# Values step per batch, order of the first loads, and the queue of the emptying copies in a one-core decoder layer

## The diff under test

Self-attention has one `pv` step for each batch. It makes both pairs' products, in two column ranges of `pv_bank`, and is followed by one `o_hi` and one `o_lo`. SyncE loads x tile 1 behind the first two weight pieces, then the four small loads, and x tiles 2 and 3 between the later pieces. The emptying copies are issued by ScalarE behind `o_hi` of batches 1 to 13. The list of steps is a new one; its beginning is shown.

```diff
 STEPS = """
-xT.0 xT_hi.0 bias.s.0 xT_lo.0 xT.1 xT_hi.1 xT_lo.1 xT.2 bias.s.1 xT_hi.2 xT_lo.2 xT.3 w_hi.0 bias.s.2 xT_hi.3
-w_lo_v.0 w_hi.1 check.2 xT_lo.3 bias.s.3 w_lo_v.1 check.3 w_hi.2 v.0 check.4 qk.0 w_lo_v.2 check.5 v_out.0 check.6
...
+check.2 check.3 xT.0 check.4 xT_hi.0 bias.s.0 xT_lo.0 check.5 w_hi.0 xT.1 check.6 w_hi.1 w_lo_v.0 bias.s.1 xT_hi.1
+w_lo_v.1 check.7 cT.0 cT_hi.0 c_load.2 xT_lo.1 check.8 cT_lo.0 v.0 check.9 v.1 v_out.0 w_hi.2 check.10 qk.0 v_out.1
+w_lo_v.2 check.11 xT.2 qk_out.0 check.12 w_hi.3 bias.s.2 rot.0 xT_hi.2 w_lo_p.3 w_hi.4 xT_lo.2 cT.1 rot_sum.0
...
+def product(pair):
+    return ("pv",) + ((pair[0], pair[1], 1) if pair[0] == "s" else tuple(pair[:3]))
...
                 for k in range(2):
                     load_piece(k)
+                load_x(1)
+                for dst, src in (
+                    (qkv_bias[:, :], qkv_b.rearrange("(o n) -> o n", o=1).broadcast_to([TT, 3 * D])), (rotary[:, :, :].rearrange("p j w -> p (j w)"), c_rotary),
+                    (own[:, :], c_own), (out_bias[:, :], out_b.rearrange("(o n) -> o n", o=1).broadcast_to([TT, D])),
+                ):
+                    sp.dma_start(dst, src).then_inc(small_in, 16)
                 load_c(0)
+                load_x(2)
                 load_piece(2)
                 for k in (3, 4):
                     load_piece(k)
                 load_c(1)
+                load_x(3)
...
                     elif kind == "c_load":
                         load_c(n)
-                        if n >= 4:
-                            for j in ((0, 1) if n == 4 else (n - 3,)):
-                                empty(j)
...
                 act.dma_start(ident[:, :], c_ident).then_inc(ident_in, 16)
-                for dst, src in (
-                    (qkv_bias[:, :], qkv_b.rearrange("(o n) -> o n", o=1).broadcast_to([TT, 3 * D])), (rotary[:, :, :].rearrange("p j w -> p (j w)"), c_rotary), (own[:, :], c_own),
-                    (out_bias[:, :], out_b.rearrange("(o n) -> o n", o=1).broadcast_to([TT, D])),
-                ):
-                    act.dma_start(dst, src).then_inc(small_in, 16)
-                for t in range(1, XS):
-                    act.dma_start(xs[:, t, :], x.rearrange("b t d -> (b t) d")[TT * t:TT * (t + 1), :]).then_inc(x_in[t], 16)
+                def empty(j):
+                    chunk = rows.rearrange("(e j r) w -> e j (r w)", e=NE + 1, r=P)[:, j, :]
+                    act.dma_start(chunk, c_empty.rearrange("(o r) w -> o (r w)", o=1).broadcast_to([NE + 1, P * ROW])).then_inc(emptied[j // 2], 16)
...
                             if side == "s":
-                                i = act.copy(oS[0][:, c, to], pv_bank[:, t])
+                                i = act.copy(oS[0][:, :, to], pv_bank[:, 0:2 * T].rearrange("p (q t) -> p q t", q=2)[:, :, t])
...
                         o_high.mark(i, step)
+                        if side == "s" and c == 1 and 1 <= b <= CAP // P:
+                            empty(b - 1)
...
                     elif kind == "pv":
                         _, side, b, c = step
-                        p = pair_place[step[1:]]
-                        k = [unit_place[step[1:] + (u,)] % SLOTS for u in range(2)]
-                        for u in range(2):
-                            wait(*copy_of(step[1:] + (u,)))
+                        mine = [(side, b, q) for q in range(2)] if side == "s" else [(side, b, c)]
+                        p = pair_place[mine[0]]
+                        k = {pair[2]: [unit_place[pair + (u,)] % SLOTS for u in range(2)] for pair in mine}
+                        for pair in mine:
+                            for u in range(2):
+                                wait(*copy_of(pair + (u,)))
                         if p:
-                            wait(*o_low.at(("o_lo",) + pairs[p - 1]))
+                            wait(*o_low.at(("o_lo",) + product(pairs[p - 1])[1:]))
                         wait(*taken(("v", b) if side == "s" else ("V", b, c)))
                         if side == "s":
-                            for h in range(2):
-                                for half in range(KC):
-                                    for u in range(2):
-                                        head = half * P // HD + 2 * (2 * c + u) + h
-                                        r, w = 32 * (2 * half + u), (half * 2 + h) * T
-                                        i = pe.matmul(pv_bank[r:r + 32, 0:T], vS[:, b % 2, head, :], probsT[:, k[u], w:w + T],
-                                                      start=(h == 0), stop=(h == 1), skip_group_check=True)
+                            for q in range(2):
+                                for h in range(2):
+                                    for half in range(KC):
+                                        for u in range(2):
+                                            head = half * P // HD + 2 * (2 * q + u) + h
+                                            r, w = 32 * (2 * half + u), (half * 2 + h) * T
+                                            i = pe.matmul(pv_bank[r:r + 32, q * T:(q + 1) * T], vS[:, b % 2, head, :], probsT[:, k[q][u], w:w + T],
+                                                          start=(h == 0), stop=(h == 1), skip_group_check=True)
```

More of the change, by code:

```diff
@@ L87 @@
[L87 to L106, removed]
@@ L137 @@
[L137 to L141, removed]
@@ new lines @@
+w_lo_v.1 check.7 cT.0 cT_hi.0 c_load.2 xT_lo.1 check.8 cT_lo.0 v.0 check.9 v.1 v_out.0 w_hi.2 check.10 qk.0 v_out.1
+w_lo_v.2 check.11 xT.2 qk_out.0 check.12 w_hi.3 bias.s.2 rot.0 xT_hi.2 w_lo_p.3 w_hi.4 xT_lo.2 cT.1 rot_sum.0
+c_load.3 cT_hi.1 w_lo_v.4 qk.1 check.13 cT_lo.1 check.14 qkT.0 qk_out.1 qkT_out_a.0 check.15 K.0.0 rot.1 keys_p.0
+w_hi.5 xT.3 K_out_v.0.0 bias.s.3 scores.s.0.0 xT_hi.3 rot_sum.1 w_lo_p.5 K.0.1 xT_lo.3 max.s.0.0.0 max.s.0.0.1
+w_hi.6 max.s.0.1.0 qkT.1 K_out_v.0.1 exp.s.0.0.0 w_lo_p.6 qkT_out_v.1 qk.2 max.s.0.1.1 late.0 keys_v.1 K.0.2
@@ new lines @@
+rot_sum.3 norm.s.1.0.1 o_hi.s.0.1 v.2 inv.s.1.1 V_out.1.1 norm.s.1.1.0 o_lo.s.0.1 turn.s.1.0.0 v_out.2 scores.s.2.0
+norm.s.1.1.1 copy_a.s.1.0.0 turn.s.1.0.1 max.s.2.0.0 qkT.3 copy_a.s.1.0.1 max.s.2.0.1 cT.2 exp.s.2.0.0 max.s.2.1.0
+turn.s.1.1.0 c_load.4 qkT_out_v.3 copy_v.s.1.1.0 cT.3 exp.s.2.0.1 keys_p.3 c_load.5 keys_v.4 turn.s.1.1.1
+max.s.2.1.1 exp.s.2.1.0 copy_v.s.1.1.1 inv.s.2.0 pv.s.1.1 norm.s.2.0.0 exp.s.2.1.1 norm.s.2.0.1 turn.s.2.0.0
+copy_v.s.2.0.0 o_hi.s.1.1 cT_hi.2 inv.s.2.1 turn.s.2.0.1 o_lo.s.1.1 cT_hi.3 norm.s.2.1.0 cT_lo.2 copy_a.s.2.0.1
@@ new lines @@
+cT_lo.3 out.0 norm.s.2.1.1 v.3 added.s.0 stats.s.0 turn.s.2.1.0 scores.s.3.0 copy_a.s.2.1.0 v_out.3 rstd.s.0
+turn.s.2.1.1 max.s.3.0.0 K.1.0 copy_a.s.2.1.1 max.s.3.0.1 exp.s.3.0.0 max.s.3.1.0 ln.s.0 pv.s.2.1 K_out_v.1.0
+exp.s.3.0.1 x_load.4 yT.0 max.s.3.1.1 v.4 bias.x.0 yT_out_v.0 o_hi.s.2.1 K.1.1 inv.s.3.0 exp.s.3.1.0 v_out.4
+norm.s.3.0.0 o_lo.s.2.1 norm.s.3.0.1 out.1 exp.s.3.1.1 K_out_v.1.1 turn.s.3.0.0 added.s.1 K.1.2 copy_v.s.3.0.0
+stats.s.1 turn.s.3.0.1 inv.s.3.1 K_out_a.1.2 rstd.s.1 xT.4 copy_v.s.3.0.1 scores.s.4.0 xT_hi.4 norm.s.3.1.0 ln.s.1
@@ new lines @@
+K.1.3 max.s.4.0.0 norm.s.3.1.1 x_load.5 max.s.4.0.1 exp.s.4.0.0 max.s.4.1.0 bias.s.4 turn.s.3.1.0 xT_lo.4
+max.s.4.1.1 yT.1 copy_a.s.3.1.0 bias.x.1 yT_out_v.1 exp.s.4.0.1 turn.s.3.1.1 K_out_v.1.3 Q.0.0 copy_v.s.3.1.1
+exp.s.4.1.0 inv.s.4.0 norm.s.4.0.0 pv.s.3.1 Q_out_v.0.0 norm.s.4.0.1 exp.s.4.1.1 turn.s.4.0.0 v.5 copy_v.s.4.0.0
+o_hi.s.3.1 inv.s.4.1 Q.0.1 v_out.5 norm.s.4.1.0 o_lo.s.3.1 norm.s.4.1.1 turn.s.4.0.1 Q_out_a.0.1 out.2
+copy_v.s.4.0.1 Q.0.2 added.s.2 stats.s.2 rstd.s.2 qk.4 Q_out_a.0.2 ln.s.2 x_load.6 yT.2 qk_out.4 turn.s.4.1.0
@@ new lines @@
+bias.x.2 scores.x.0.0 copy_a.s.4.1.0 rot.4 turn.s.4.1.1 Q.0.3 copy_a.s.4.1.1 max.x.0.0.0 max.x.0.0.1 exp.x.0.0.0
+rot_sum.4 pv.s.4.1 yT_out_v.2 Q_out_a.0.3 qkT.4 o_hi.s.4.1 xT.5 exp.x.0.0.1 qkT_out_v.4 scores.x.0.1 bias.s.5
+o_lo.s.4.1 keys_v.5 xT_hi.5 out.3 mask.2 max.x.0.1.0 scores.x.1.0 added.s.3 exp.x.0.1.0 inv.x.0.0 xT_lo.5
+norm.x.0.0.0 stats.s.3 v.6 norm.x.0.0.1 max.x.0.1.1 turn.x.0.0.0 v_out.6 qk.5 rstd.s.3 exp.x.0.1.1 copy_v.x.0.0.0
+max.x.1.0.0 ln.s.3 turn.x.0.0.1 exp.x.1.0.0 scores.x.1.1 inv.x.0.1 copy_v.x.0.0.1 x_load.7 norm.x.0.1.0 max.x.1.0.1
@@ new lines @@
+Q.1.2 exp.s.5.1.0 inv.s.5.0 norm.s.5.0.0 norm.s.5.0.1 o_hi.x.1.0 turn.x.1.1.1 o_lo.x.1.0 Q_out_a.1.2 Q.1.3
+copy_v.x.1.1.1 exp.s.5.1.1 pv.x.1.1 Q_out_a.1.3 inv.s.5.1 norm.s.5.1.0 turn.s.5.0.0 o_hi.x.1.1 scores.s.6.0
+norm.s.5.1.1 copy_a.s.5.0.0 o_lo.x.1.1 turn.s.5.0.1 max.s.6.0.0 wo.0 copy_a.s.5.0.1 max.s.6.0.1 exp.s.6.0.0
+max.s.6.1.0 max.s.6.1.1 exp.s.6.0.1 turn.s.5.1.0 added.x.0 xT.6 exp.s.6.1.0 inv.s.6.0 scores.x.2.0 copy_v.s.5.1.0
+id.0 norm.s.6.0.0 stats.x.0 norm.s.6.0.1 xT_hi.6 turn.s.5.1.1 max.x.2.0.0 V.2.1 exp.s.6.1.1 copy_v.s.5.1.1 rstd.x.0
@@ new lines @@
+xT_lo.6 bias.s.6 ln.x.0 turn.s.6.0.0 inv.s.6.1 V_out.2.1 pv.s.5.1 exp.x.2.0.0 norm.s.6.1.0 max.x.2.0.1 rT.0
```

(79 more changed lines are left out.)

199 lines of the change are left out of this document (54 added, 145 removed).

## The computation

```python
# x: 16 batches x 100 rows x 256; ctx: 16 x 361 x 256
def self_attention(x):                     # 16 heads of 16
    q, k, v = split(x @ qkv_w + qkv_b)     # rotary on q and k
    weights = softmax(q @ k.T * 16 ** -0.5)
    return (weights @ v) @ out_w + out_b   # weights @ v: the step "pv.s"
x = layernorm(x + self_attention(x))
x = layernorm(x + cross_attention(x, ctx)) # 16 heads of 64, causal, padded
x = layernorm(x + experts(x))              # the best of 14 experts for each row, 256 -> 512 -> 256
```

## The kernel as it stood

| | |
|---|---|
| time, median of 3 | 551.65 us (548.68 to 552.34) |
| profiled execution, its own time | 552.26 us |
| its span | 550.4 us |
| busy: PE / PEld | 479.3 us (87%) / 405.4 us (74%) |
| busy: DVE / ACT / POOL | 352.6 us (64%) / 304.2 us (55%) / 216.1 us (39%) |
| mean granted clock of TensorE | 0.95 |

### Profiler output for the unedited kernel

How to read it: one execution, slowest core, us unless ns; L and a number is a source line. 1 busy time by engine, 2 the same in 40 slices (tenths; PEclk the granted TensorE clock), 3 DMA queues, 4 the chain that set the end, 5 groups by cost and what they waited for, 6 DMA issues and landing times. The chain is left out here.

```text
span 550.4 us, 12563 instructions
## 1 busy us (share of the span) xinstructions
PE 479.3 (87%) x4430; PEld 405.4 (74%) x4430; DVE 352.6 (64%) x989; ACT 304.2 (55%) x1417; POOL 216.1 (39%) x296
## 2 busy tenths in 40 slices
PE   0477775989999999999999999999999882899992
...
DVE  0399863788796976797587858864855333355553
ACT  1256752567786576678377757666655620434420
...
PEclk9989986999999999999999999999999866799997
DMA  7770291000044036100810800080305602999300
GB/s 202 159 175 15 86 323 61 10 11 1 2 153 163 20 108 207 31 11 1 269 46 2 304 21 1 20 298 19 129 27 173 226 8 81 325 371 372 109 24 16
DMA packets 38200, 63.03 MB, mean 115 GB/s; under 512 B 10435, under 2 KB 31412, under 8 KB 37419
## 3 DMA queue, kind: packets, MB, share of 16 engines
...
## 5 line engine op out<-in xcount | busy, mean ns | idle before, releaser
L974 ACT ACTIVATE probs<-bank,neg_max 100x100 f32<-100x100 f32 x512 | 170.2, 377 | 32.1 <-DVE neg_max L1096 24.6
L884 POOL TENSOR_TENSOR probs<-probs,row_inv 100x400 f32<-100x400 f32 x128 | 110.6, 884 | 113.8 <-DVE row_inv L1101 113.5
L974 ACT ACTIVATION_READ_ACCUMULATOR probs<-bank,neg_max 100x1 f32 x512 | 122.3, 240 | 0.0
L1096 DVE TENSOR_REDUCE neg_max<-bank 100x4 f32<-100x400 f32 x128 | 68.0, 565 | 11.8 <-PE bank L1389 5.9
L1400 PE MATMUL bank<-ident,probs 100*100 100x100 f32 x512 | 67.9, 255 | 5.0 <-DVE probsT L1108 2.0
L1400 PEld LDWEIGHTS bank<-ident,probs 100*100 100x100 f32 x512 | 49.8, 130 | 17.7 <-issue 6.2
L983 ACT COPY probsT<-bank 100x400 f32<-100x400 f32 x63 | 31.5, 501 | 40.2 <-PE bank L1400 39.3
L1244 PE MATMUL bank<-cT_h,W_K 128*128 128x200 f32 x256 | 51.5, 288 | 1.6 <-DVE kX L1024 1.5
L1317 PE MATMUL bank<-yT,W_Q 128*128 128x250 f32 (+1 forms) x224 | 50.1, 366 | 1.7 <-DVE yT L1020 1.5
L1108 DVE COPY probsT<-bank 100x400 f32<-100x400 f32 x65 | 37.0, 570 | 17.0 <-PE bank L1400 16.8
L1244 PEld LDWEIGHTS bank<-cT_h,W_K 128*128 128x128 f32 x256 | 42.6, 198 | 3.6 <-DVE kX L1024 1.9
...
## 6 DMA issues: line engine op xcount, KB each, us to landing
expert_rows<-c_empty SPq DMA_DIRECT2D x13, 1935.0 KB, 10.0
...
```

Source lines behind the costliest of these rows:

```text
L884: probs_ready.mark(pool.tensor_tensor(v, v, r, ALU.mult), step)
L974: i = act.activation(probs[:, k % SLOTS, w], sc_bank[p % 2 * 2 + u][0:T, w], ACT.Exp, bias=neg_max[:, k % SLOTS, h:h + 1], accum_out=row_s ...
L1096: max_ready.mark(dve.tensor_reduce(neg_max[:, k % SLOTS, :], src, AX_X, ALU.max, negate=True), step)
```

## Measured

The edit saved 4.0% of the run time.

The changed kernel takes 529.5 us (median of 4, 528.88 to 532.4) against 552.0 us (median of 4, 548.68 to 556.29): ratio 0.9599, 95% interval 0.9523 to 0.9674. That is 22.5 us less; the forecast was 14 less, and the time lies 0.5 us under the forecast range. The profiled execution took 529.48 us, with a span of 527.7 us.

What follows compares the result with a forecast made beforehand. Between 100 and 200 us only TensorE's own work was taken to set the time, with the reserve mostly ahead of that stage. The terms 1 + 8.5 + 5 gave about 14 us less: 538 us, range 530 to 546.

Steps and rivals of the forecast that it cites:

- the hole: TensorE's 8.48 us wait at 79.8 us for an x tile issued behind emptying copies; closing it gains 8.5 us.
- the head: Start of the kernel, running on VectorE's work: this work can start some 8 us earlier, counted as 5 us gained.
- The merged product step: Self-attention's products with values: as many and as wide, TensorE's work not shortened; saved eviction copies gain 1 us over kernel.
- The tail: End of the kernel: it keeps its work; the new order of steps may cost or give 2 us.
- The way to the other side: Emptying copies hold ScalarE's sequencer; TensorE waits 2 us for each of 13, 26 us; kernel 564 us; chance of slower 0.04.

## Afterwards

### Why the prediction was wrong

The prediction said 14 us less; the kernel became 22.5 us faster. The direction and the places were right: a wait of 8.48 us of TensorE for x tile 4 (the hole) closed, the head became shorter, and the merged products gained. All three were sized too low, and the reasons given for two of them were not those at work.

The main cause of the outcome is these three parts together, in a list of steps made for them. Put back one at a time in the changed kernel (529.5 us), the first loads cost 4.0 us, the emptying copies 8.1 us and the two product steps per batch 10.6 us; with all three put back, so that only the new list was left, it took 552.15 us, the time of the kernel before. The copies are the best shown of the three: with nothing else changed in the kernel before than to issue one for each batch, they gave 9.1 us from ScalarE and 10.2 us from SyncE. How the remaining 13 us divide between first loads, merged products and list depends on the list of steps they are measured in.

- **The merged product step: said 1 us, and this is the step that failed.** The prediction argued that self-attention's products stay "as many and as wide", so that TensorE's work is not shortened, and gave 1 us for the saved evictions. As many and as wide is not as long: 32 products in one run keep TensorE for 0.82 us, two runs of 16 for 0.98 us, which is 2.6 us over 16 batches. With two evictions but one product step the kernel took 529.93 us, so the eviction, to which the prediction gave its 1 us, is worth nothing that can be told from the spread. With two product steps again the kernel took 540.13 us, 10.6 us more: 2.6 to 3.6 us of longer products, 3.0 us more waits of TensorE, and a stretch of 8 us at a granted clock of 0.55 and 0.59. But most of this is the new list with steps for which it was not made. From the scores of batch 4 to the experts' block the changed kernel takes 369.3 us, 378.7 with two steps again, and the old list with two steps and spaced copies 369.9 and 372.6. The prediction had no term for the list there. How much the merge alone brings in the old list stays open.
- **The end of attention: no term.** The long stretch of attention took 5.5 us less than in the trace of the kernel before, and TensorE was busy 6.2 us less for 3535 products. Much of this is the granted clock, 0.83 for 0.69 in the last 36.9 us. This part is not shown to come from the change: with only the queue of the copies changed, which left the median as it was (553.51 us), the trace (the fastest of ten runs, 548.59 us) shows 0.87 there, and 371.4 us for the stretch where the kernel before took 374.9.
- **The hole: said 8.5 us, right in size, wrong in mechanism.** The prediction put the wait for x tile 4 down to three emptying copies ahead of it in SyncE's queue, and the cure to their move to ScalarE's queue, one for each batch. In the kernel before, the copies on ScalarE's queue at their old places, three at a time, changed nothing in the time (553.51 against 552.3 us; 5.93 us of wait for the tile). Left on SyncE's queue but issued one for each batch they gave the whole gain (542.06 us, no wait). What closed the hole is that fewer copies are under way at a time on shared transfer engines. The stretch from the scores of batch 3 to those of batch 4 shrank by 9.9 us, 1.4 more than said; its granted clock rose from 0.75 to 0.96. The prediction counted 1 us for the low clock behind the wait, where the row that it used (0.81 over 11.75 us) gives up to 0.19 x 11.75 = 2.2.
- **The head: said 5 us, mis-sized.** The first scores came 8.9 us earlier (29.7 for 38.6 us), those of batch 3 still 7.6 us; against the two kernels with the old list and spaced copies those of batch 3 came 9.2 and 11.3 us earlier. VectorE's weight work began 12.8 us earlier (7.32 for 20.16 us), not 8, and a new wait of 5.70 us for the first context tile took part back. With the first loads put back alone that work began at 12.26 us and the first scores came at 33.8 us: the loads are 4.1 of the 8.9 us, the rest belongs to the new list, which takes the projection's weights behind the first x tile. The kernel with only the new list, loads and all else as before, kept 2.4 us of it at the first scores and nothing at batch 3.
- **The tail: said no change within 2 us, right for the experts' block.** From its first product to the end it took 83.50 us before and 83.79 after.
- **The way to the other side did not happen.** It had each copy hold ScalarE's sequencer as long as the transfer lasts. The trace after shows 0.85 to 0.97 us for an issue, and ScalarE's busy time is 304.2 us before and after.
